# Local attention scores as quadrant matmuls of two token tiles, with the last attention's weights cast by the scalar engine

## Chip, cores and metric

One core of a Trainium2 chip runs the whole program in one launch. The metric is the device time of that launch in microseconds (us), as the median of several runs.

## What is computed

The input `X` is 4 x 512 x 128. Four parts follow each other, each over 4 batches of 512 tokens (the first attention is causal and has one head, the last has 8 heads and no mask). In the second part, two layers deep, each layer's attention is local:

```python
h = shift_token(x)
q, k, v = jnp.split(h @ wqkv, 3, axis=-1)        # 8 heads of 64
q = l2norm(q) * qs
k = l2norm(k) * ksc
q, k = rotary_xpos(q, k)
# windows of 64 tokens; each looks at the window before and at itself
sim = jnp.einsum('bhwid,bhwjd->bhwij', bq * 8.0, look_around(bk))
mask = (i < j) | (i > j + WINDOW) | (j == -1)
attn = jax.nn.softmax(jnp.where(mask, -jnp.finfo(sim.dtype).max, sim), axis=-1)
out = jnp.einsum('bhwij,bhwjd->bhwid', attn, look_around(bv))
x = x + out @ wo
...                                               # layer norm, gated GELU, residual
```

The last part's weights `w_gate`, `w_up` and `w_down` are int32 and are multiplied by 1/127.

## The kernel before

Each engine runs an order of its own, written out as a string in `ORDER`: a letter is a kind of work (`CODES` lists them), and its n-th occurrence is the n-th item of that kind. A second string, `BANKS`, gives each job of TensorE one of 7 PSUM banks. A job on TensorE waits until the bank's former job has been read, and counts up `bank_filled`; the scalar and vector engines wait for that count (`ring.filled`) and count up `act_used` and `dve_used`. Three buffers named `weights` hold the exponentials of softmax tiles of all attentions. So the tables set the order, and semaphores set the time.

The local part has 16 units `u`: 2 layers x 4 batches x 2 halves of the heads (4 heads each). A unit has 4 token tiles of 128 tokens, so 64 tiles `T` in all. The steps of one tile are:

- `wQK`: split matmuls for queries and keys (high and low parts, three matmuls through L216 to L218), sums of squares (ScalarE L725, VectorE L954), rotation (VectorE L965 and L972 `rot_b`, GpSimd L545 adds), `wNORM` and `wNA` (GpSimd, the last L571).
- `wQT`: TensorE transposes `rot` (L1204). ScalarE copies the keys into `KT` (L747) and the queries into `QBD` with two copies of 64 partitions (L745, L746). `QBD` is block diagonal: the queries of head 0 of a pair in its upper rows, of head 1 in its lower rows, zeros elsewhere. GpSimd clears it once at the start (L514).
- `wS`: two mask matmuls in bf16 (L1214), then four fp32 matmuls `QBD` x `KT` (L1220), one for each window `w` and head pair `p`, 128 rows, 128 columns, all in one bank.
- `wE`: VectorE's maxima (L979 `wnegmax`), four exponentials on ScalarE (L683). `wI`: reciprocal (L987) and the multiply by it on GpSimd (L577). `wTR`: four transposes (L1228), copied to `wT` (L756, two buffers).
- `wAV`: eight fp32 matmuls of `wT` with `V` (L1245), each on 64 of the 128 array columns, head 0 and head 1 in turn; they fill half a bank. ScalarE casts the high part to `OTH` (L762), VectorE takes the low part `OTL` (L992). `wWO` multiplies these by `wo`.

The last attention's weights come in five parts of 256, 896, 768, 1024 and 384 columns through the `stage` buffer (`aLW`, letter J). For each, VectorE casts the high part (L856) and, for the two integer parts, first converts and scales them (L854, L855). GpSimd subtracts for the low part (L534). Parts are loaded one after the other, each when the former part's low part is done.

The L1245 and L1220 matmuls are fp32: the profile has two records of each, two LDWEIGHTS and two MATMUL.

## Time and profile before

| | us |
|---|---|
| median of 3 runs | 749.66 (749.49 to 749.85) |
| profiled execution | 750.74 |
| its span (first to last instruction) | 748.7 |
| TensorE busy (share) | 703.5 (94%) |
| VectorE busy | 601.8 (80%) |
| ScalarE busy | 568.5 (76%) |
| GpSimd busy | 506.6 (68%) |

Busy times are unions over the run. A TensorE record is longer than the time until the next one starts, since matmuls are pipelined: what a group costs is the distance from its first start to the start of what follows. The chain is the work that ended last, followed back from the end: an operation on it delayed the end, one off it didn't. The share of an engine in it is not evenly spread over the run.

### The profile page before, as it was taken

What the parts mean: (1) busy time and instruction counts of PE and PEld (TensorE: products, weight loads), DVE (VectorE), ACT (ScalarE), POOL (GpSimd) and SP (SyncE); (2) the same over time, 40 slices, a digit from 0 to 9 for tenths busy, and PEclk for the clock granted to TensorE, in tenths of its full rate; (3) what the DMA queues carried; (4) which work ended last, traced back from release to release, by engine and by line L of the source; (5) the groups of instructions that cost most, each with busy time, mean ns of one, the idle gap of its engine ahead of it and who ended that gap; (6) DMA issues with size and microseconds to landing.
All of it is one profiled execution on the core that took longest, in us unless ns stands there. A gap on an engine that the chain in (4) does not pass through costs nothing.

```text
span 748.7 us, 15685 instructions
## 1 busy us (share of the span) xinstructions
PE 703.5 (94%) x5368; PEld 602.9 (81%) x5368; DVE 601.8 (80%) x1362; ACT 568.5 (76%) x1599; POOL 506.6 (68%) x621
## 2 busy tenths in 40 slices
PE   5578999998999999999999999999999999999997
PEld 4466787877788787877788988888888988898886
DVE  6969788687787887998887778788877879888775
ACT  5568888998889898797977967766667756776664
POOL 5978878888889889899868455444554445444452
PEclk9679999999999999999999999999999999999999
DMA  7300001001000000210000000000000000000000
GB/s 219 96 23 1 23 2 28 18 2 43 8 26 23 23 22 23 68 40 23 22 2 22 1 1 2 0 1 16 0 2 1 16 0 2 1 2 15 1 0 15
DMA packets 14990, 15.60 MB, mean 21 GB/s; under 512 B 1728, under 2 KB 12736, under 8 KB 14912
## 3 DMA queue, kind: packets, MB, share of 16 engines
q1 hardware_dynamic: 14912, 14.61, 6.9%
q8 instruction: 43, 0.70, 0.4%
q14 instruction: 35, 0.29, 0.1%
HBM read 7.26 MB, written 1.05 MB: 11 GB/s over the span
## 4 chain that ended last, share of the span: by engine, by line
PE 65%; POOL 18%; DVE 8%; ACT 5%; issue 3%; DMA 1%; SPq 1%; POOLq 0%; DVEq 0%; ACTq 0%
PE bank L216 14%; PE bank L217 13%; PE bank L218 13%; PE bank L1113 7%; PE bank L1220 4%; POOL rot L545 3%; PE bank L1204 3%; POOL rot L571 3%; PE bank L1245 3%; POOL weights L577 2%; PE bank L1228 2%; PE y_ps L216 1%; POOL w_l L529 1%; PE y_ps L218 1%; PE y_ps L217 1%
## 5 line engine op out<-in xcount | busy, mean ns | idle before, releaser
L583 POOL TENSOR_TENSOR weights<-weights,inv 128x512 f32<-128x512 f32 (+3 forms) x144 | 145.1, 1013 | 129.4 <-DVE inv L901 129.2
L676 ACT ACTIVATE weights<-bank,negmax 128x512 f32<-128x512 f32 (+3 forms) x144 | 97.5, 677 | 36.8 <-DVE negmax L894 20.0
L908 DVE TENSOR_TENSOR WL<-bank,WH 128x512 fp32r<-128x512 f32 (+3 forms) x144 | 94.9, 662 | 16.5 <-ACT WH L699 8.7
L699 ACT CAST WH<-bank 128x512 fp32r<-128x512 f32 (+3 forms) x144 | 82.2, 572 | 30.6 <-PE bank L1113 29.2
L894 DVE TENSOR_REDUCE negmax<-bank 128x1 f32<-128x512 f32 (+3 forms) x144 | 95.0, 660 | 12.4 <-PE bank L218 9.5
L545 POOL TENSOR_TENSOR rot<-rot,rot_b 128x512 f32<-128x512 f32 x64 | 83.6, 1307 | 23.7 <-DVE rot_b L972 23.7
L683 ACT ACTIVATE weights<-bank,wnegmax 128x128 f32<-128x128 f32 x256 | 91.6, 383 | 5.7 <-PE bank L1228 3.0
L1113 PE MATMUL bank<-ident,weights 128*128 128x128 f32 x552 | 84.0, 273 | 0.3 <-ACT weights L676 0.3
L216 PE MATMUL bank<-WH,VH 128*128 128x256 f32 x280 | 80.2, 286 | 0.9 <-DVE WL L908 0.8
L217 PE MATMUL bank<-WL,VH 128*128 128x256 f32 x280 | 79.0, 282 | 0.0
L218 PE MATMUL bank<-WH,VL 128*128 128x256 f32 x280 | 79.0, 282 | 0.0
L577 POOL TENSOR_TENSOR weights<-weights,winv 128x512 f32<-128x512 f32 x64 | 68.3, 1068 | 14.4 <-DVE winv L987 14.4
L1113 PEld LDWEIGHTS bank<-ident,weights 128*128 128x128 f32 x552 | 67.0, 141 | 13.6 <-ACT weights L676 0.8
L571 POOL TENSOR_TENSOR rot<-rot,norm_inv 128x512 f32<-128x512 f32 x64 | 67.8, 1061 | 0.0
L1220 PE MATMUL bank<-KT,QBD 128*128 128x128 f32 x512 | 67.6, 275 | 0.0
L601 POOL TENSOR_TENSOR HL<-gl,HH 128x512 fp32r<-128x512 f32 (+1 forms) x36 | 46.2, 1285 | 24.7 <-DVE gl L941 24.4
L1220 PEld LDWEIGHTS bank<-KT,QBD 128*128 128x128 f32 x512 | 62.2, 192 | 0.7
L954 DVE TENSOR_REDUCE sumsq<-sq 128x8 f32<-128x512 f32 x64 | 43.5, 680 | 19.9 <-ACT sq L725 15.8
L216 PEld LDWEIGHTS bank<-WH,VH 128*128 128x128 f32 x280 | 53.0, 189 | 7.1 <-ACT weights L676 0.9
L683 ACT ACTIVATION_READ_ACCUMULATOR weights<-bank,wnegmax 128x1 f32 x256 | 56.6, 221 | 0.0
L216 PE MATMUL bank<-KH,QH 128*128 128x512 f32 x128 | 55.6, 434 | 0.0
L217 PEld LDWEIGHTS bank<-WL,VH 128*128 128x128 f32 x280 | 53.2, 190 | 1.7
(183 smaller groups left out, 2109.5 us busy)
## 6 DMA issues: line engine op xcount, KB each, us to landing
V<-V SPq DMA_DIRECT2D x32, 192.0 KB, 2.9
V<-l_w_all_in SPq DMA_DIRECT2D x6, 259.5 KB, 3.2
gl<-l_w_all_in SPq DMA_DIRECT2D x6, 259.5 KB, 3.1
x_tok<-l_x_in SPq DMA_DIRECT2D x4, 256.0 KB, 6.2
out_dram<-x_tok SPq DMA_DIRECT2D x4, 256.0 KB, 2.3
KT<-l_rotary_in SPq DMA_DIRECT2D x1, 512.0 KB, 4.3
tables<-l_w_all_in SPq DMA_DIRECT2D x1, 512.0 KB, 3.6
tables<-l_w_all_in SPq DMA_DIRECT2D x1, 448.0 KB, 3.5
```

Source lines behind the costliest of these rows:

```text
L216: nc.tensor.matmul(out, lh, rh, start=start, stop=False)
L217: nc.tensor.matmul(out, lh, rl, start=False, stop=False)
L218: return nc.tensor.matmul(out, ll, rh, start=False, stop=stop)
L545: nc.gpsimd.tensor_tensor(rot[:, i, :], rot[:, i, :], rot_b[:, i % 2, :], ALU.add)\
L571: nc.gpsimd.tensor_tensor(r, r, k, ALU.mult).then_inc(norm_applied, 1)
L583: nc.gpsimd.tensor_tensor(w, w, inv[:, T % 8:T % 8 + 1].to_broadcast([P, n]), ALU.mult)\
L676: nc.scalar.activation(weights[:, k, 0:n], ps[:, 0:n], ACT.Exp, bias=negmax[:, T % 8:T % 8 + 1], accum_out=rowsum[:, T % 8:T % 8 + 1]).the ...
L683: last = nc.scalar.activation(weights[:, k, c * P:(c + 1) * P], ps[:, c * P:(c + 1) * P], ACT.Exp, bias=wnegmax[:, T % 8, c:c + 1], accum_ ...
L894: nc.vector.tensor_reduce(negmax[:, T % 8:T % 8 + 1], bank[:, ring.bank(item), 0:n], AX_X, ALU.max, negate=True).then_inc(max_ready, 1)
L908: nc.vector.tensor_tensor(WL[:, half % 2, 0:n, q:q + P], ps[:, 0:n * P].rearrange("p (k q) -> p k q", q=P), f32(WH[:, half % 2, 0:n, q:q + ...
L1113: last = nc.tensor.transpose(ps[:, k * P:(k + 1) * P], weights[:, slot_of[item], k * P:(k + 1) * P], ident[:])
L1220: last = nc.tensor.matmul(ps[:, c:c + P], QBD[:, T % NQB, p, w, :, :].rearrange("p h q -> p (h q)"), KT[:, u % 2, p, k0:k0 + P], start=Fal ...
```

## The change

- **Scores in pairs.** `wS` still has 64 items. Each now fills its bank with the mask only (one matmul of 512 columns, or two of 256 in the first pair of a unit). The odd item of a pair then waits for the pair's second `wQT` and makes all scores of both token tiles: 16 fp32 matmuls of 64 contraction rows, 64 output rows and 128 columns. Head `h` of a pair picks the row half of the array and the bank, window `w` the column half; the order is (h, w) = (0,0), (1,1), (0,1), (1,0). A bank now holds one head of each pair for two token tiles. The second mask is adapted to that. Whoever reads a bank of the pair waits for the odd item.
- `QBD`, its two copies and its clearing become one copy to `QT`.
- **Values in pairs.** `wAV` has 32 items of 16 matmuls that fill a whole bank, with one cast and one low part each. `wT` gets four buffers.
- **Last weights.** ScalarE casts all five high parts, the integer ones with the scale in the same instruction. The integer parts' low parts are one instruction each on VectorE; GpSimd keeps the other three.
- `ORDER` and `BANKS` are written anew for all engines.

```diff
     "s": ("wS", [(g,) for g in range(NT)]), "e": ("wE", [(g,) for g in range(NT)]),
     "i": ("wI", [(g,) for g in range(NT)]), "r": ("wTR", [(g,) for g in range(NT)]),
...
     "PE": (
-        "NVQKqqSqSqSSppppNQKtqtRqStRqtsqRSRsNOrRVZRQsSsvKtqrtsqtvqRtqrSrsvsvprpsNwvQtKqtrqrtSqRtsqOvRsvZSrVsv"
```

The middle of it:

```diff
+        def wait_last_low(eng, n):
+
+            on_dve = sum(k <= n for k in LW_INTS)
+            if on_dve:
+                eng.wait_ge(lw_low_dve, on_dve)
+            if n + 1 - on_dve:
+                eng.wait_ge(lw_low_pool, n + 1 - on_dve)
...
                     k = 1 + 2 * half
                     nc.gpsimd.memset(f32(WH[:, half, k, 0:P]), 0.0).then_inc(consts_set, 1)
                     nc.gpsimd.memset(f32(WL[:, half, k, 0:P]), 0.0).then_inc(consts_set, 1)
-                nc.gpsimd.memset(QBD[:], 0.0).then_inc(consts_set, 1)
```

```diff
                         act.wait_ge(masks_loaded, 16)
                         nc.scalar.copy(masks[:], mask32).then_inc(consts_ready, 1)
+                    elif kind == "aLW":
+                        n = item[1]
+                        high, _, src, ints = lw_parts[n]
+                        act.wait_ge(lw_loaded, 16 * (n + 1))
+                        act.wait_ge(bank_filled, ring.filled(("wW2", B - 1), ("aQ", B - 1), ("aK", B - 1)))
+                        whole = stage[:, 0:src.shape[1]]
+                        if ints:
+                            nc.scalar.activation(high, whole.bitcast(I32), ACT.Copy, scale=1.0 / 127.0).then_inc(lw_high, 1)
+                        else:
+                            nc.scalar.copy(high, whole).then_inc(lw_high, 1)
...
-                        act.wait_ge(consts_set, 7)
-                        src = ps[:, 0:2 * P].rearrange("p (c w q) -> p c w q", c=2, w=2)
-                        nc.scalar.copy(QBD[0:64, n % NQB, :, :, 0, :], src[0:64])
-                        nc.scalar.copy(QBD[64:128, n % NQB, :, :, 1, :], src[64:128])
+                        nc.scalar.copy(QT[:, n % NQB, :, :], ps[:, 0:2 * P].rearrange("p (c t) -> p c t", c=2))
                         nc.scalar.copy(KT[:, u % 2, :, i * P:(i + 1) * P],
...
-                        nc.scalar.copy(OTH[:, :, t * P:(t + 1) * P],
-                                       ps[:, 0:2 * P].rearrange("p (c t) -> p c t", c=2)).then_inc(act_used, 1)
+                        nc.scalar.copy(OTH[:, :, t * 2 * P:(t + 1) * 2 * P],
+                                       ps.rearrange("p (c t) -> p c t", c=2)).then_inc(act_used, 1)
...
                     elif kind == "aLW":
                         n = item[1]
-                        high, _, src, ints = lw_parts[n]
-                        whole = stage[:, 0:src.shape[1]]
-                        dve.wait_ge(lw_loaded, 16 * (n + 1))
-                        dve.wait_ge(bank_filled, ring.filled(("wW2", B - 1), ("aQ", B - 1), ("aK", B - 1)))
-                        if ints:
-                            link(nc.vector.tensor_copy(whole, whole.bitcast(I32)))
-                            link(nc.vector.tensor_scalar(whole, whole, 1.0 / 127.0, None, ALU.mult))
-                        nc.vector.tensor_copy(high, whole).then_inc(lw_high, 1)
+                        high, low, src, _ = lw_parts[n]
+                        dve.wait_ge(lw_high, n + 1)
+                        nc.vector.scalar_tensor_tensor(low, stage[:, 0:src.shape[1]].bitcast(I32), 1.0 / 127.0, f32(high),
+                                                       ALU.mult, ALU.subtract).then_inc(lw_low_dve, 1)
```

```diff
                     elif kind == "wS":
                         T = item[1]
-                        u, t = T // TU, T % TU
-                        pe.wait_ge(act_used, ring.act[("wQT", u, t)])
+                        u, t = T // TU, T % TU // 2
                         pe.wait_ge(consts_ready, 2)
-                        for w in range(2):
-                            m = 1 if (t == 0 and w == 0) else 2
-                            mask = masks[:, m:m + 1, :].to_broadcast([P, 2, P])
-                            nc.tensor.matmul(ps[:, w * 2 * P:(w + 1) * 2 * P], ident_bf[:], mask,
-                                             start=w == 0, stop=False)
-                        for w in range(2):
-                            k0 = max(2 * t + w - 1, 0) * WIN
-                            for p in range(2):
-                                c = (2 * w + p) * P
-                                last = nc.tensor.matmul(ps[:, c:c + P],
-                                                        QBD[:, T % NQB, p, w, :, :].rearrange("p h q -> p (h q)"),
-                                                        KT[:, u % 2, p, k0:k0 + P], start=False, stop=w == 1 and p == 1)
+                        mask_of = lambda m, n: masks[:, m:m + 1, :].to_broadcast([P, n, P])
+                        if t == 0:
+                            nc.tensor.matmul(ps[:, 0:2 * P], ident_bf[:], mask_of(1, 2), start=True, stop=False)
+                            last = nc.tensor.matmul(ps[:, 2 * P:4 * P], ident_bf[:], mask_of(2, 2), start=False, stop=False)
+                        else:
+                            last = nc.tensor.matmul(ps[:], ident_bf[:], mask_of(2, 4), start=True, stop=False)
+                        if T % 2:
+
+                            pe.wait_ge(act_used, ring.act[("wQT", u, 2 * t + 1)])
+                            for a in range(2):
+                                i = 2 * t + a
+                                for p in range(2):
+                                    c = (2 * a + p) * P
+                                    for h, w in ((0, 0), (1, 1), (0, 1), (1, 0)):
+                                        d, q = slice(h * DH, (h + 1) * DH), slice(w * WIN, (w + 1) * WIN)
+                                        k0 = max(2 * i + w - 1, 0) * WIN
+                                        last = nc.tensor.matmul(bank[q, ring.bank(("wS", T - 1 + h)), c:c + P],
+                                                                QT[d, (NI * u + i) % NQB, p, q],
+                                                                KT[d, u % 2, p, k0:k0 + P], start=False,
+                                                                stop=a == 1 and p == 1)
                         last.then_inc(bank_filled, 1)
                     elif kind == "wTR":
                         T = item[1]
@@ -1230,26 +1253,26 @@
                         last.then_inc(bank_filled, 1)
                     elif kind == "wAV":
                         g = item[1]
-                        u, t = g // TU, g % TU
-                        pe.wait_ge(act_used, ring.act[("wTR", g)])
...
-                                    c = (2 * w + p) * P + h * WIN
-                                    d = (2 * p + h) * DH
-                                    last = nc.tensor.matmul(ps[h * 64:h * 64 + 64, p * P + w * WIN:p * P + (w + 1) * WIN],
-                                                            V[:, u % 2, j, d:d + DH], wT[:, g % 2, c:c + WIN],
-                                                            start=True, stop=True)
+                        for a in range(2):
+                            for w in range(2):
+                                j = max(2 * (2 * t + a) + w - 1, 0)
+                                for p in range(2):
+                                    for h in range(2):
+                                        c = (2 * a + p) * P + w * WIN
+                                        d, o = (2 * p + h) * DH, p * 2 * P + a * P + w * WIN
+                                        last = nc.tensor.matmul(ps[h * DH:(h + 1) * DH, o:o + WIN],
+                                                                V[:, u % 2, j, d:d + DH], wT[:, (2 * g + h) % 4, c:c + WIN],
+                                                                start=True, stop=True)
                         last.then_inc(bank_filled, 1)
```

On TensorE, in the second layer's first half, where one unit's tiles end and the next begin. Before, a tile of values (L1245), transposes of weights (L1228), and a tile of scores (L1220) with its two masks (L1214):

```order
L216 MATMUL bank<-OTH,w_h 128x512
L217 MATMUL bank<-OTL,w_h 128x512
L218 MATMUL bank<-OTH,w_l 128x512
L1245 MATMUL bank<-wT,V 64x64 x8
L1228 MATMUL bank<-ident,weights 128x128 x4
L1245 MATMUL bank<-wT,V 64x64 x8
L1214 MATMUL bank<-masks,ident_bf 128x256 x2
L1220 MATMUL bank<-KT,QBD 128x128 x4
L1245 MATMUL bank<-wT,V 64x64 x8
```

After (L1242 are the quadrant scores, L1268 the values, L1231 the mask, L1251 the transposes of weights, L221 to L223 the split matmuls; this pair's first mask stands ten rows ahead of the second, with nine split matmuls between them):

```order
L221 MATMUL bank<-nH,w_h 85x512
L222 MATMUL bank<-nL,w_h 85x512
L223 MATMUL bank<-nH,w_l 85x512
L1231 MATMUL bank<-masks,ident_bf 128x512
L1242 MATMUL bank<-KT,QT 64x128 x16
L1268 MATMUL bank<-wT,V 64x64 x16
L1251 MATMUL bank<-ident,weights 128x128 x4
```

Scores and values of a tile each stood by themselves; now they stand in blocks for two tiles, and the first bank of the pair is taken earlier than its scores are made.

On ScalarE, behind a unit's last GELU. Before (sq is the sum of squares' input):

```order
L756 COPY wT<-bank 128x512
L683 ACT_TABLE_LOAD
L683 ACTIVATE weights,wrowsum<-bank,wnegmax 128x128 x4
L725 ACTIVATE sq<-bank 128x512
L745 COPY QBD<-bank 64x4x64
L746 COPY QBD<-bank 64x4x64
L747 COPY KT<-bank 128x2x128
L699 CAST WH<-bank 128x3x128
L745 COPY QBD<-bank 64x4x64
L746 COPY QBD<-bank 64x4x64
L747 COPY KT<-bank 128x2x128
```

After:

```order
L775 COPY wT<-bank 128x512
L781 CAST OTH<-bank 128x2x256
L765 COPY QT<-bank 128x256
L766 COPY KT<-bank 128x2x128
L705 ACT_TABLE_LOAD
L705 ACTIVATE weights,wrowsum<-bank,wnegmax 128x128 x4
L747 ACTIVATE sq<-bank 128x512
L775 COPY wT<-bank 128x512
L765 COPY QT<-bank 128x256
L766 COPY KT<-bank 128x2x128
L705 ACTIVATE weights,wrowsum<-bank,wnegmax 128x128 x4
```

One copy less stands in front of each copy to `KT`.

On VectorE, around the third part of the last weights, of 768 integer columns. Before:

```order
L1001 TENSOR_TENSOR xresT<-bank,xresT 128x512
L867 TENSOR_TENSOR x_tok<-bank,x_tok 128x512
L854 CAST tables<-tables 128x768
L855 TENSOR_SCALAR tables<-tables 128x768
L856 CAST w_h<-tables 128x768
L954 TENSOR_REDUCE sumsq<-sq 128x8
L965 TENSOR_TENSOR rot<-bank,tables 128x512
L972 TENSOR_TENSOR rot_b<-bank,tables 128x8x32 x2
L992 TENSOR_TENSOR OTL<-bank,OTH 128x2x128
```

After:

```order
L1007 TENSOR_TENSOR OTL<-bank,OTH 128x2x256
L969 TENSOR_REDUCE sumsq<-sq 128x8
L980 TENSOR_TENSOR rot<-bank,tables 128x512
L987 TENSOR_TENSOR rot_b<-bank,tables 128x8x32 x2
L870 SCALAR_TENSOR_TENSOR w_l<-tables,w_h 128x768
L994 TENSOR_REDUCE wnegmax<-bank 128x4
L969 TENSOR_REDUCE sumsq<-sq 128x8
L980 TENSOR_TENSOR rot<-bank,tables 128x512
```

The conversion, the scaling and the cast, three rows, are gone from here, and the low part, which was GpSimd's, is one row.

## Rows read from the trace of the kernel before

**Rows 1.** the page: busy line of the engines, and the chain by engine
```profile
PE 703.5 (94%) x5368; PEld 602.9 (81%) x5368; DVE 601.8 (80%) x1362; ACT 568.5 (76%) x1599; POOL 506.6 (68%) x621
...
PE 65%; POOL 18%; DVE 8%; ACT 5%; issue 3%; DMA 1%; SPq 1%; POOLq 0%; DVEq 0%; ACTq 0%
```

**Rows 2.** by stretch: length, then busy PE, PEld, DVE, ACT, POOL; clock, DMA, GB/s
```profile
40.00:375.00 335.00, 315.84 (x2712) 263.40 (x2713) 276.76 (x634) 291.46 (x931) 290.65 (x394) 0.99 0.09 23
375.00:749.00 374.00, 367.60 (x2582) 324.07 (x2580) 295.65 (x655) 256.07 (x629) 184.93 (x182) 1.00 0.02 5
```

**Rows 3.** the chain that ended last, shares of 40 to 375 us by line
```profile
by line: PE bank L216 7.4%; PE bank L218 6.3%; PE bank L217 6.3%; POOL rot L571 6.0%; PE bank L1204 5.8%; PE bank L1220 5.8%; POOL rot L545 5.3%; issue 5.2%; POOL weights L577 4.9%; PE bank L1245 3.5%; ACT weights L683 2.6%; POOL HL L601 2.
```

**Rows 4.** TensorE in order of time, merged: start, length, operation, count
```profile
252.37 0.39 PE L218 MATMUL bank<-w_h,hl 128*128 128x512 f32 x1
252.61 0.39 PE L1214 MATMUL bank<-masks,ident_bf 128*128 128x256 bf16 x2
252.84 1.06 PE L1220 MATMUL bank<-KT,QBD 128*128 128x128 f32 x8
253.73 0.60 PE L1204 MATMUL bank<-ident,rot 128*128 128x128 f32 x4
254.17 0.38 PE L1214 MATMUL bank<-masks,ident_bf 128*128 128x256 bf16 x2
...
257.47 0.69 PE L1245 MATMUL bank<-wT,V 128*64 128x64 f32 x16
258.09 0.66 PE L1228 MATMUL bank<-ident,weights 128*128 128x128 f32 x4
258.67 0.69 PE L1245 MATMUL bank<-wT,V 128*64 128x64 f32 x16
```

**Rows 5.** the same view, where two tiles' values follow each other
```profile
168.50 1.15 PE L1245 MATMUL bank<-wT,V 128*64 128x64 f32 x32
169.58 0.66 PE L1228 MATMUL bank<-ident,weights 128*128 128x128 f32 x4
```

**Rows 6.** ScalarE in order of time: the copies of one tile's queries and keys
```profile
208.85 0.37 ACT L745 COPY QBD<-bank 64x256 f32<-64x256 f32 x1 [0.23 <-PE bank L1204]
209.23 0.37 ACT L746 COPY QBD<-bank 64x256 f32<-64x256 f32 x1
```

**Rows 7.** groups by line and shape: busy us, mean ns, idle before
```profile
L908 DVE TENSOR_TENSOR WL<-bank,WH 128x512 fp32r<-128x512 f32 x132 | 89.9, 685 | 15.2 <-ACT WH L699 7.5 <-PE bank L218 5.9 <-ACT OTH L762 0.4
...
L699 ACT CAST WH<-bank 128x512 fp32r<-128x512 f32 x132 | 77.5, 589 | 29.9 <-PE bank L1113 28.6
...
L992 DVE TENSOR_TENSOR OTL<-bank,OTH 128x256 fp32r<-128x256 f32 x64 | 26.5, 415 | 4.6 <-ACT OTH L762 4.0 <-PE bank L1245 0.5
...
L762 ACT CAST OTH<-bank 128x256 fp32r<-128x256 f32 x64 | 24.3, 384 | 12.9 <-PE bank L1245 12.5
```

**Rows 8.** groups by line, VectorE from 295 to 345 us: the last weights
```profile
L856 DVE CAST w_h<-tables 128x896 fp32r<-128x896 f32 (+3 forms) x4 | 3.7, 918 | 0.1
...
L854 DVE CAST tables<-tables 128x768 f32<-128x768 int32 (+1 forms) x2 | 2.2, 1092 | 0.0
...
L855 DVE TENSOR_SCALAR tables<-tables 128x768 f32<-128x768 f32 (+1 forms) x2 | 1.6, 820 | 0.1
...
L856 DVE CAST wqk_h<-tables 128x256 fp32r<-128x256 f32 x1 | 1.5, 1455 | 0.0
```

**Rows 9.** GpSimd in order of time, the start of the run
```profile
11.67 0.73 POOL L522 TENSOR_TENSOR tables<-KT,h_tok 128x256 f32<-128x256 f32 x1 [5.49 <-DMA cols<-l_cols_in]
```

**Rows 10.** the chain from 309 to 335 us: shares, and pieces with start and length
```profile
by line: POOL weights L577 26.0%; POOL w_l L534 24.0%; POOL rot L545 22.6%; POOL rot L571 17.8%; POOL nL L595 4.8%; POOL newton L554 1.3%; issue 1.1%; POOL sumsq L552 1.1%; POOL norm_inv L563 1.0%; POOL norm_inv L553 0.9%; POOL newton L562 
...
315.71 1.00 POOL weights L577
...
318.03 1.31 POOL weights L577
...
320.66 1.80 POOL w_l L534
```

154 lines of the change are left out of this document (79 added, 75 removed).

## The prediction

> **What bounds the kernel now.** I first read the page's busy line and its chain by engine [rows 1]: TensorE is busy 703.5 us of 748.7 and makes 65% of the chain, GpSimd 18%, VectorE 8%, ScalarE 5%. Then the table by stretch [rows 2] splits the run. From 375 us on TensorE is busy 367.6 of 374.0 us, so hardly anything but TensorE work counts there. From 40 to 375 us, where nearly all of the local layers run, no engine leads: TensorE 315.8 of 335, ScalarE 291.5, GpSimd 290.7, VectorE 276.8. The chain of that stretch [rows 3] moves from engine to engine: split matmuls, then GpSimd's rotation and normalisation (6.0% and 5.3%), then scores and transposes. So there an operation that is taken away is worth a part of its length, the part in which its engine is on the chain. I take that part from [rows 1]: TensorE 0.65 x 748.7 / 703.5 = 0.69; VectorE 0.08 x 748.7 / 601.8 = 0.10; ScalarE 0.05 x 748.7 / 568.5 = 0.066. GpSimd is treated by place, below.
>
> **TensorE, scores.** Before, a tile has 4 fp32 matmuls, 8 records, that follow each other every 0.111 us: 0.89 us from 252.84 to 253.73 [rows 4]. Half of each stationary block is zeros. After, a pair of tiles has 16 matmuls, 32 records, on a quarter of the array each, with the same 128 moving columns. One alone would take 2 x 0.111 = 0.22 us. How far quarters overlap no row shows. The nearest row is the values matmul (L1245), which uses halves of the array in turn, with 64 moving columns: a record alone should take half of 0.111, 0.056 us; one tile's 16 records take 0.62 us and two tiles' 32 take 1.08 [rows 4, 5], so 16 more cost 0.46, 0.029 each. That is two at a time. The two records of one fp32 matmul lie behind each other on the same part of the array and can't overlap; the overlap is that of a matmul's second record with the next one's first. Since starts keep the order of the program, I expect the same of quarters: a slot of 0.112 us holds two records, 16 matmuls take 17 slots, 1.90 us. The bounds are 16 x 0.056 = 0.89 (all four quarters at once) and 16 x 0.223 = 3.57 (none).
>
> Each change of the array's division costs too. A tile of values takes 0.62 where the added one took 0.46, so 0.16 more; and the four transposes between two such tiles take 0.58 us, against 0.44 for four behind scores [rows 4], 0.14 more: 0.30 us for each island in another division. The values now come for two tiles at once: 32 islands where there were 64, less four that [rows 5] is one of and that were joined already. 28 x 0.30 = -8.4 us. The scores become 32 islands: 32 x (1.90 + 0.25, since the lone first slot is counted) = 68.8 against 64 x 0.89 = 57.0, +11.8 us. The masks cost the same: two of 256 columns 0.23 us, one of 512 columns 0.24 [rows 4]. **TensorE's sum is +3.4 us, at 0.69 +2.4 us.** The waste of the zeros is not won back; it goes from empty rows into waiting slots.
>
> A sentence on the Trainium skill: "TensorE: Matmul & The Clock Gate", Part 3 (packing small matmuls) says that tiles of the array run concurrently, the group taking about one matmul's time plus some 4 ns for each further tile. By that rule all four quarters overlap, and the scores are the rival "four at once" below.
>
> **ScalarE.** Before, each tile's queries are two copies of 64 partitions, each holding the engine for 0.38 us: the second starts at 209.23, the first at 208.85 [rows 6]. After, one copy of 128 partitions and the same 256 columns, as the keys' copy: -0.38 x 64 = -24.3 us. The values' cast: 64 x 0.384 = 24.3 become 32 casts of a full bank, each as L699's, 0.589 [rows 7]: 18.8, -5.5 us. It gains the five weight casts, 3328 columns in all; at 0.589 us for 512 that is +3.8 us. Sum -26.0 us, at 0.066 **-1.7 us**. Between 0 (other engines set the pace) and 0.10 of them, VectorE's share: 0 to -2.6.
>
> **VectorE.** The values' lows: 64 x 0.415 = 26.5 become 32 x 0.685 (L908's form) = 21.9 [rows 7], -4.6. The last attention's weights: 3.7 + 2.2 + 1.6 + 1.5 = 9.0 us go away [rows 8]. The two integer lows come in, 1152 columns in one pass with a multiply; by L908's 0.685 for 512, 1.5 us. Sum -12.1, at 0.10 **-1.2 us**. Who waits for these casts is GpSimd.
>
> **GpSimd.** Its clearing of QBD goes. Behind it GpSimd stands 5.49 us until the tables' transfer lands at 11.67 [rows 9], so this brings nothing. From 309 to 335 us the chain is GpSimd's almost alone: weights 26.0%, w_l 24.0%, rot 22.6% and 17.8% [rows 10]. Two lows leave that queue, the one of 768 columns (1.80 us in the chain) and the one of 384 (by its columns about 1.0): -2.8 us [rows 10]. Beside VectorE's casts from SBUF to SBUF GpSimd's own operations are longer: the multiply of weights takes 1.31 us at 318.03 and 1.00 at 315.71 [rows 10]. Beside the casts stand four GpSimd rows; about 0.3 each gives back 1.2 us. Sum -4.0. VectorE is busy there nearly as much; between -4.0 and -1.5 I take **-4.0 us**, since the chain stays on GpSimd through all of these rows.
>
> The Trainium skill, "SBUF — State Buffer", section "Who interferes with whom", says that a VectorE instruction in a two-port mode, and one with two SBUF inputs against a GpSimd reader, shuts GpSimd out for its whole length. By it the new integer lows, with two SBUF inputs, would take back the 1.2 us and a little more, and the term would be -2.5 in place of -4.0.
>
> **Orders.** All five tables are new. What this does alone no row prices; I take 0 and keep 5 us to either side, a quarter of TensorE's idle time in the stretch (335.0 - 315.8 = 19.2) [rows 2].
>
> **Sum:** 2.4 - 1.7 - 1.2 - 4.0 = -4.5 us. The profiled execution, 750.74 us with a span of 748.7, would become 746.2. It lies 1.1 above the median of the runs, 749.66, and these I expect at **745.2 us**. With the bounds of the single terms and the orders: 738 to 752.
>
> **Rivals.**
> Four at once. If all quarters overlap, a pair's scores take 0.89 us in place of 1.90, 32 us less TensorE work. Of the stretch's chain [rows 3] the listed TensorE rows make 35%; with the shorter ones I take 0.42: -13 us, 732. For it: different quarters share neither weights nor partitions. Against: a matmul's two records go to the same quarter, and starts keep their order (two at a time in [rows 4, 5]). Chance 0.12.
>
> One at a time. Until now only column halves are used together; no row shows two row halves at once. If they wait for each other, a pair takes 3.57, +53 us of TensorE work. TensorE's idle time hides at most 19 of it: some 780 us. Chance 0.06.
>
> **The pair as a wait (slower).** All 16 quarters stand behind the copy of the pair's second queries and keys, and both tiles' maxima and exponentials behind the last of them. The first tile's bank is held from its mask to then; at the place shown in the order nine 512-column matmuls lie between, 9 x 0.24 = 2.1 us, one of seven banks. The first tile's way (maximum, exponentials, weights by GpSimd, transpose) starts later by one GpSimd step at least, 1.06 us (weights 1.00 in [rows 10]). GpSimd is idle 335.0 - 290.7 = 44 us of the stretch and TensorE 19, so there is some cover, and other units' work stands between. From 4.5 / 32 = 0.14 us per pair that isn't covered the change brings nothing; at 0.4 us per pair it costs 12.8 - 4.5 = +8: 753 us. For it: GpSimd's rotation and normalisation have 11% of the chain here and ScalarE's exponentials 2.6% [rows 3], so the loop from rotation to scores is late at times already. Chance 0.22.
>
> Nothing to measure. Relief and islands cancel, as ScalarE's share of the chain is small and GpSimd's gain is taken up by the next wait, VectorE: 749.5. Chance 0.08.
>
> **How the numbers follow.** Forecast case 0.52, four at once 0.12, pair wait 0.22, one at a time 0.06, nothing 0.08. A measurement of this kernel can tell about 0.2%, 1.5 us, from no change. Faster: 0.12 and 0.48 of the forecast case, 0.60. Same: 0.08 and 0.04 of the forecast case, its edge: 0.12. Slower: 0.28. The range is 731 to 757: it takes in four at once and the pair wait up to 0.4 us and a little more, and leaves out one at a time and the tails.
>
> **What would show it.** In the profile after, scores as x32 lasting 1.90 us from first to last record (0.9 or 3.6 are the rivals), islands of values x32 at 1.08; ScalarE's busy time down by some 26 us, VectorE's by 12, GpSimd's by 4 and the clearing; GpSimd's rows beside the weight casts back at 1.0; TensorE's idle time from 40 to 375 us not above 19. If TensorE's matmuls wait longer for ScalarE's KT or weights than now, the pair wait has come. I am wrong if quarters overlap otherwise than halves, or if the new orders alone move more than 5 us.

## The result and the profile after

The changed kernel takes 733.15 us (median of 4 runs, 732.45 to 733.46), the one before 749.75 beside it (749.49 to 749.87). The ratio is 0.9778, 95% interval 0.9761 to 0.9795: 16.6 us less, 2.2%. Forecast was 745.2. The profiled executions, 750.74 and 732.45, lie 18.3 apart, so the stretches read from them below add up to more than 16.6.

The page after, busy line and chain by engine, as in [rows 1]:

```profile
PE 680.6 (93%) x5848; PEld 569.7 (78%) x5848; DVE 592.1 (81%) x1323; ACT 541.2 (74%) x1508; POOL 500.3 (69%) x618
...
PE 70%; DVE 12%; POOL 8%; ACT 6%; issue 4%; DMA 0%; DVEq 0%; POOLq 0%; ACTq 0%
```

By stretch, as in [rows 2] (length; busy PE, PEld, DVE, ACT, POOL; clock, DMA, GB/s):

```profile
40.00:375.00 335.00, 310.18 (x3227) 244.24 (x3228) 279.76 (x622) 278.35 (x872) 298.17 (x402) 0.98 0.09 23
375.00:730.00 355.00, 348.06 (x2537) 308.40 (x2535) 280.62 (x623) 241.02 (x592) 174.22 (x173) 1.00 0.02 5
```

TensorE's busy time fell by 22.9 us, where +3.4 was forecast. ScalarE's fell by 27.3 (forecast 26.0), VectorE's by 9.7 (12.1), GpSimd's by 6.3, of which its clearing of `QBD` was 1.8. GpSimd's part of the chain went from 18% to 8%. Over these two stretches the granted clock is 0.98 and 1.00 of full, 0.99 and 1.00 before [rows 2], so it is no part of the gain.

TensorE in order of time around one pair of tiles, to be held against [rows 4] (start, length, operation, count):

```profile
158.23 0.28 PE L1228 MATMUL bank<-masks,ident_bf 128*128 128x256 bf16 x1
158.35 0.27 PE L1229 MATMUL bank<-masks,ident_bf 128*128 128x256 bf16 x1
158.56 1.10 PE L1242 MATMUL bank<-KT,QT 64*64 64x128 f32 x32
159.59 0.50 PE L221 MATMUL bank<-HH,w_h 128*128 128x512 f32 x1
```

This is the line that decides the prediction. From the first of the 32 score records to the next work pass 1.03 us. Inside, the 32 starts cover 0.835 us: four records, one for each quarter of the array, start within 20 ns, the next four 0.16 us behind them, and every further four 0.11 us behind the four ahead. All four quarters run together. The forecast had two.

Groups by line and shape (busy us, mean ns, idle before), for the second look at the terms:

```profile
L1268 PE MATMUL bank<-wT,V 128*64 128x64 f32 x1024 | 36.9, 225 | 0.4 <-DVE rot_b L987 0.4
L1242 PE MATMUL bank<-KT,QT 64*64 64x128 f32 x1024 | 35.3, 275 | 0.0
...
L765 ACT COPY QT<-bank 128x256 f32<-128x256 f32 x64 | 25.6, 400 | 12.4 <-PE bank L1220 11.6 <-PE bank L1242 0.6
L1007 DVE TENSOR_TENSOR OTL<-bank,OTH 128x512 fp32r<-128x512 f32 x32 | 21.8, 681 | 3.7 <-ACT OTH L781 3.7
L781 ACT CAST OTH<-bank 128x512 fp32r<-128x512 f32 x32 | 19.1, 597 | 17.1 <-PE bank L1268 17.0
```

And the same groups of the kernel before, which the rows ahead don't have:

```profile
L1220 PE MATMUL bank<-KT,QBD 128*128 128x128 f32 x512 | 67.6, 275 | 0.0
...
L1245 PE MATMUL bank<-wT,V 128*64 128x64 f32 x1024 | 43.2, 228 | 1.0 <-DVE rot_b L972 0.5 <-ACT wT L756 0.3
```

Scores went from 67.6 to 35.3 us busy, values from 43.2 to 36.9, since they come for two tiles at once. The chain from 309 to 335 us, which was GpSimd's almost alone in [rows 10], after:

```profile
by line: issue 10.4%; PE bank L221 8.2%; DVE w_l L870 6.6%; DVE HH L953 5.8%; ACT weights L705 5.5%; PE bank L223 5.5%; PE bank L222 5.4%; DVE rot_b L987 5.4%; ACT L800 4.9%; DVE sumsq L969 4.9%; PE bank L1268 4.2%; PE bank L1242 4.0%; ACT 
```

**Where the gain comes from.** Cut both runs at the first and the last score matmul. Between them lie (same columns as above) in the kernel before

```profile
47.53:435.94 388.41, 369.25 (x3197) 310.82 (x3196) 319.42 (x732) 333.99 (x1062) 321.82 (x430) 1.00 0.08 20
```

and in the changed one

```profile
50.03:420.09 370.06, 347.12 (x3680) 277.58 (x3679) 304.40 (x679) 306.28 (x967) 315.88 (x428) 0.99 0.08 22
```

The stretch is 18.35 us shorter; all that lies outside it took 360.3 us before and 360.3 after. So the whole gain lies where the local scores are made. TensorE does 22.1 us less there and stands idle 22.9 us where it stood 19.2. From 47 to 433 us what it waits for longest in sum is now VectorE's `tokbuf`, 7.2 us where it was 1.9.

### The profile page after: what moved, and what is told of

Same layout as the page of the kernel before. It is cut to its first block, busy times and chain, and to the rows that moved or that the text cites. A ratio compares the mean times of both kernels' runs of the same rounds, so it can differ in the third digit from the quotient of the medians.

```text
span 730.4 us, 16442 instructions
## 1 busy us (share of the span) xinstructions
PE 680.6 (93%) x5848; PEld 569.7 (78%) x5848; DVE 592.1 (81%) x1323; ACT 541.2 (74%) x1508; POOL 500.3 (69%) x618
## 3 DMA queue, kind: packets, MB, share of 16 engines
HBM read 7.26 MB, written 1.05 MB: 11 GB/s over the span
## 4 chain that ended last, share of the span: by engine, by line
PE 70%; DVE 12%; POOL 8%; ACT 6%; issue 4%; DMA 0%; DVEq 0%; POOLq 0%; ACTq 0%
PE bank L221 15%; PE bank L223 14%; PE bank L222 14%; PE bank L1129 8%; PE bank L1268 3%; PE bank L1242 3%; PE bank L1251 2%; PE bank L1220 2%; ACT weights L705 2%; POOL rot L557 2%; DVE rot_b L987 2%; PE y_ps L221 2%; DVE sumsq L969 1%; PE y_ps L223 1%; PE y_ps L222 1%
## 5 line engine op out<-in xcount | busy, mean ns | idle before, releaser
L595 POOL TENSOR_TENSOR weights<-weights,inv 128x512 f32<-128x512 f32 (+3 forms) x144 | 143.4, 1006 | 124.2 <-DVE inv L916 124.0
L557 POOL TENSOR_TENSOR rot<-rot,rot_b 128x512 f32<-128x512 f32 x64 | 82.1, 1282 | 14.8 <-DVE rot_b L987 14.5
L221 PE MATMUL bank<-WH,VH 128*128 128x256 f32 x280 | 81.8, 292 | 0.7 <-DVE WL L923 0.7
L223 PE MATMUL bank<-WH,VL 128*128 128x256 f32 x280 | 79.5, 284 | 0.0
L583 POOL TENSOR_TENSOR rot<-rot,norm_inv 128x512 f32<-128x512 f32 x64 | 67.6, 1056 | 0.0
L221 PE MATMUL bank<-KH,QH 128*128 128x512 f32 x128 | 57.6, 450 | 0.0
L221 PEld LDWEIGHTS bank<-WH,VH 128*128 128x128 f32 x280 | 53.9, 192 | 4.1 <-ACT WH L721 0.9
L221 PE MATMUL bank<-w_h,hh 128*128 128x256 f32 (+1 forms) x128 | 52.1, 407 | 4.5 <-ACT weights L705 1.9
L969 DVE TENSOR_REDUCE sumsq<-sq 128x8 f32<-128x512 f32 x64 | 43.4, 678 | 13.8 <-ACT sq L747 10.1
L223 PEld LDWEIGHTS bank<-WH,VL 128*128 128x128 f32 x280 | 53.9, 192 | 0.0
```

The costliest lines, as they stand in the source:

```text
L221: nc.tensor.matmul(out, lh, rh, start=start, stop=False)
L223: return nc.tensor.matmul(out, ll, rh, start=False, stop=stop)
L557: nc.gpsimd.tensor_tensor(rot[:, i, :], rot[:, i, :], rot_b[:, i % 2, :], ALU.add)\
L583: nc.gpsimd.tensor_tensor(r, r, k, ALU.mult).then_inc(norm_applied, 1)
L595: nc.gpsimd.tensor_tensor(w, w, inv[:, T % 8:T % 8 + 1].to_broadcast([P, n]), ALU.mult)\
```

## The experiments

The theories: **T1**, the overlap of the quarters saves TensorE's time, and this is most of the gain. **T2**, ScalarE, VectorE and GpSimd are relieved, TensorE's saving is worth little. **T3**, the new orders carry the gain. All times stand against 733.15 (changed) or about 749.7 (before).

### How many quarters run together

`q_two`, the quarters of one diagonal first, then those of the other (written here as nested loops):

```diff
-for a in range(2):
-    for p in range(2):
-        for h, w in ((0, 0), (1, 1), (0, 1), (1, 0)):
+for g in (((0, 0), (1, 1)), ((0, 1), (1, 0))):
+    for a in range(2):
+        for p in range(2):
+            for h, w in g:
```

> The changed kernel with the 16 score matmuls of a head in another order: first the eight of the quadrant pair on one diagonal, alternating, then the eight of the other diagonal, so that never more than two quadrants are in turn. In the changed kernel a pair's 32 records start within 0.84 us, in fours 109 ns apart. If a quadrant's next matmul needs 0.11 us and only different quadrants overlap, two at a time give 16 steps of 0.109 = 1.75 us for a pair, 0.9 us more than now, times 32 pairs = 28 us more of TensorE. Theory T1 (the overlap of four quarters, priced at 0.4 to 0.7 of TensorE's time, is most of the gain): 744 to 753 us. Rival T2 (the relief of ScalarE, VectorE and GpSimd under the new orders is the gain, TensorE's saving little): 733 to 737 us.

`q_one`, `for h, w in (...)` as the outermost loop, so that a quarter's four matmuls stand in a row:

> The changed kernel with each quadrant's four matmuls of a head in a row, one quadrant after the other. If matmuls overlap only across quadrants, a pair takes 32 steps of 0.109 = 3.5 us, save for the three borders between quadrants, 2.6 us more than now and 84 us more for 32 pairs. With so much more TensorE becomes nearly all of the path, so T1 gives 795 to 815 us. T2 (TensorE's saving has little price until TensorE is full; the profile has about 50 us of it not busy): 765 to 790 us. A third way, that the quadrants' order in the program doesn't matter because TensorE takes matmuls of other quadrants ahead: 733 us here and in the run before.

Measured: **744.64** (ratio to before 0.9931 [0.9914, 0.9947]) and **772.08** (1.0300 [1.0284, 1.0316]). TensorE in order of time in the one and in the other:

```profile
161.50 1.59 PE L1239 MATMUL bank<-KT,QT 64*64 64x128 f32 x32
163.03 0.50 PE L221 MATMUL bank<-HH,w_h 128*128 128x512 f32 x1
```

```profile
170.31 2.56 PE L1239 MATMUL bank<-KT,QT 64*64 64x128 f32 x32
172.80 0.50 PE L221 MATMUL bank<-HH,w_h 128*128 128x512 f32 x1
```

The same 32 records take 1.03, 1.53 or 2.49 us to the next work, by their order alone. Overlap is a matter of which quarters are next in the program. It isn't quite that simple, though: I expected 1.75 and 3.5. In both runs records of the next quarters start within 10 ns of one of the quarters ahead, where a quarter's block ends, so some of the next block runs beside the last of this one. The group's busy time is 35.3, 50.9 and 82.0 us. That is 15.6 us more for 11.5 us of time, a price of 0.74 (time gained or lost for each us of an engine's work), and 46.7 for 38.9, 0.83. T1 holds, T2 as the whole story falls.

### Each part undone in the changed kernel

`full_blocks`: scores as before in size, 8 matmuls over the whole array, in the pair's place.

```diff
-for h, w in ((0, 0), (1, 1), (0, 1), (1, 0)):
-    ... nc.tensor.matmul(bank[q, ring.bank(("wS", T - 1 + h)), c:c + P],
-            QT[d, (NI * u + i) % NQB, p, q], KT[d, u % 2, p, k0:k0 + P], ...)
+    ... nc.tensor.matmul(bank[:, ring.bank(("wS", T - 1 + a)), c:c + P],
+            QT[:, (NI * u + 2 * t + a) % NQB, p, :], KT[:, u % 2, p, k0:k0 + P], ...)
```

> The changed kernel with its orders, its one copy of Q and its weights' casts, but the scores of a pair as before in size: 8 matmuls of 128x128 by 128 columns a head pair, two heads' values mixed in each since Q isn't spread over a block-diagonal tile (scores are therefore other numbers; every size and wait stays). By the kernel before these take 1.78 us for a pair where the quadrants take 0.84 to 0.87, so 29 us more of TensorE. T1, at 0.4 to 0.7 of that: 745 to 753 us, near the kernel before. T2: 733 to 738 us. T3 (the new orders alone carry the gain): 733 to 735 us.

`two_copies`:

```diff
-nc.scalar.copy(QT[:, n % NQB, :, :], ps[:, 0:2 * P]...)
+nc.scalar.copy(QT[0:64, n % NQB, :, :], src[0:64])
+nc.scalar.copy(QT[64:128, n % NQB, :, :], src[64:128])
```

> The changed kernel with each PSUM tile of Q copied by ScalarE in two halves of 64 partitions, as before, instead of in one copy of 128: 64 more copies of about 0.38 us, 24 us more of ScalarE. T1 prices ScalarE at its share of the chain, 6%: +1.6 us, 734 to 736 us. T2 (ScalarE's relief is the main part of the gain): 741 to 748 us.

Measured: **746.84** (0.9965 [0.9952, 0.9978]) and **743.59** (0.9914 [0.9897, 0.9931]). The blocks' group is busy 62.4 us, 27.1 more, but TensorE as a whole only 19.1 more (699.7 for 680.6), since the change of division at both ends of a block goes too: behind the last score the next work starts 0.03 us later in place of 0.20. 19.1 us for 13.7 us of time is a price of 0.72, at the upper end of what T1 had. The second copy is the surprise: 24.4 us more of ScalarE (565.6 for 541.2) cost 10.4, a price of 0.43 where the share of the chain says 0.06 (0.33 if ScalarE's time is counted from start to start, 32.0 us more). TensorE's waits over the local stretch, in the changed kernel:

```profile
PE bank L221 <- ACT weights L705: 1.9, 3, 0.7
...
PE bank L221 <- ACT KT L766: 0.5, 2, 0.3
```

and with two copies:

```profile
PE bank L221 <- ACT weights L705: 3.6, 5, 0.9
PE bank L221 <- ACT KT L768: 2.9, 4, 1.0
```

In sum TensorE waits 12.4 us for ScalarE in place of 6.1. The work behind the copies (keys, exponentials) comes later by a copy each time, and ScalarE's share of the chain rises to 10%. A share read from the chain of one run is no price for making an engine's work longer. (It isn't steady either: `b_half_scores` below takes the time of the kernel before, and GpSimd has 14% of its chain for 18%.)

`full_blocks_two_copies` makes both edits:

> The changed kernel with both costs of before given back: scores as 8 matmuls of 128x128 by 128 columns a head pair (two heads' values mixed in each, so the scores are other numbers, every size and wait stays) and Q copied in two halves of 64 partitions. What is left of the change are the orders of the engines and the casts of the last attention's weights. The blocks alone cost 13.7 us, the second copy alone 10.4. If the two prices add (A: each engine holds up the other's work at other places): 733.2 + 24.1 = 757 us, 755 to 759, slower than the kernel before, and the new orders are then no gain by themselves but a loss of some 7 us, bought for engines with less work. If they share the same waits (B: whoever is late hides the other), 747 to 751 us, and orders and weights together are worth about nothing. If the orders and the weights carried a gain (C): under 746 us.

Measured: **756.21** (1.0081 [1.0065, 1.0096]). 23.1 us against 13.7 + 10.4 = 24.1: the prices add (A). With the old work in scores and Q the changed kernel is slower than the one before.

`lw_old` gives the last weights back to VectorE and GpSimd; `lw_old_early` is the same with their items earlier in the two orders.

```diff
-# ScalarE: nc.scalar.activation(high, whole.bitcast(I32), ACT.Copy, scale=1.0 / 127.0) or nc.scalar.copy(high, whole)
-# VectorE: nc.vector.scalar_tensor_tensor(low, stage.bitcast(I32), 1.0 / 127.0, high, ALU.mult, ALU.subtract)
+# VectorE: tensor_copy and tensor_scalar (integer parts), then nc.vector.tensor_copy(high, whole); lows all on GpSimd
```

> The changed kernel with the last attention's weights prepared as before: VectorE casts and scales them (two integer ones with two more passes), GpSimd makes all the lows, and their places in the orders of the two engines are earlier by a few steps. That gives VectorE about 10 us and GpSimd about 6 us back and takes ScalarE's few us of casts away. Theory T1 (scores and Q's copy are the gain; the weights at a small price): 733 to 736 us. Rival (the weights' move is a third or more of the gain, since it lies in the stretch where VectorE and GpSimd are at nine tenths): 739 to 745 us. Below 732 us would say that the casts cost more on ScalarE, which has a price of 0.43 in this stretch, than they give back on VectorE.

> The run with the last weights prepared as before (VectorE casts and scales, GpSimd makes the lows) took 746.4 us, 13.2 more than the changed kernel, and its trace shows the fourth part's cast on VectorE at 339 us although its data had landed long before: its place in VectorE's order came late, and the last low was done at 348 us instead of 331. Here the same work stands earlier, the casts of the integer parts at the places that their lows have in the changed kernel, the others 7 items or more earlier than in that run. If the 13 us were the place (P): 735 to 739 us. If they are the work itself (W: 10 us more of VectorE and 6 of GpSimd in the stretch where both are at nine tenths): 743 to 748 us.

Measured: **746.40** (0.9952 [0.9935, 0.9968]) and **745.18** (0.9943 [0.9925, 0.9960]): 13.2 and 12.0 us, in W's range. But W's reason, 10 us more of VectorE's work, isn't there: VectorE's busy time is 593.3 in `lw_old_early` for 592.1. What the time went into shows in the longest wait of TensorE from 280 to 390 us, in `lw_old_early`:

```profile
PE bank L1208 <- POOL rot L577: 8.4, 2, 4.4
```

The transposes of the queries wait for GpSimd's normalisation, which stands behind a low that waits for VectorE's cast. The same wait is 0.5 us in the changed kernel. So it is a queue behind a waiting item, at places that I chose, rather than VectorE's work.

A part of the 12.0 us is the clock. TensorE in `lw_old_early` stands 4.38 us until 336.55, and in the stretch around the end of this wait (columns as in [rows 2]) the granted clock is at its lower level, 1.2 GHz:

```profile
335.60:342.40 6.80, 5.85 (x24) 5.04 (x25) 2.44 (x11) 2.32 (x5) 6.80 (x7) 0.50 0.22 58
```

It is there from 304.9 to 308.3 us too. From first to last score matmul:

```profile
50.53:432.49 381.96, 350.98 (x3680) 280.57 (x3679) 305.58 (x687) 303.29 (x962) 317.25 (x429) 0.98 0.08 22
```

Against the changed kernel this is 11.9 us longer: 8.0 us more idle, and 3.9 us more busy with the same matmuls. The changed kernel has no such stretch between 63.7 and 729 us.

### The same amounts taken out of the kernel before

`b_one_copy` leaves out the first Q copy; `b_half_scores` halves the columns of the score matmuls; `b_half_count` leaves out half of the matmuls:

```diff
-nc.scalar.copy(QBD[0:64, n % NQB, :, :, 0, :], src[0:64])        # b_one_copy
```

```diff
-KT[:, u % 2, p, k0:k0 + P]                                        # b_half_scores
+KT[:, u % 2, p, k0:k0 + P // 2]
```

```diff
-for p in range(2):                                                # b_half_count
+for p in range(1):
```

> The kernel before with only the second of its two copies of each Q tile (the first, of the upper 64 partitions into the block-diagonal tile, is left out, so those rows stay zero and half of the heads' local scores are the mask's alone): 64 copies of 0.38 us less on ScalarE, 24 us, in the old orders. If ScalarE's price of 0.43, found in the changed kernel, holds here: 739 to 741 us. If it holds only in the new orders, which lean on a ScalarE that is ahead, and the share of the chain (6.6%) is right here: 747 to 749 us.

> The kernel before with the local scores' matmuls over 64 of their 128 columns of keys (the other half of each score block is left to the mask alone): the same 1024 matmul records, half as long, so about 28 us less of TensorE in the old orders, which is about what the quadrants take away. At the price of 0.5 that the blocks had in the changed kernel: 735 to 737 us. At the share of the chain of 0.69: 729 to 732 us. If TensorE's time is worth little as long as ScalarE, VectorE and GpSimd stay as they are (they set the first half): 744 to 748 us.

> The kernel before with half of its local score matmuls: of the two pairs of heads of each token tile only the first is multiplied (the other's score blocks hold the mask alone). Halving the columns had changed nothing, since each record still started 112 ns after the last, the time of its weights' load; halving their number must take away 256 records of 112 ns, 29 us of TensorE, about what the quadrants take away, in the old orders. At the price of 0.5 that the same 27 us had in the changed kernel: 735 to 737 us. If the old orders can't use it, as they could not use 24 us less of ScalarE (748.6 us): 745 to 748 us.

Measured: **748.58** (0.9978 [0.9969, 0.9987]), **749.30** (0.9994 [0.9984, 1.0003]) and **745.58** (0.9941 [0.9923, 0.9960]).

The second is a failed experiment with something in it. TensorE in order of time, and the weight loads of the group, there:

```profile
159.39 1.00 PE L1220 MATMUL bank<-KT,QBD 128*128 128x64 f32 x8
160.21 0.47 PE L216 MATMUL bank<-w_h,hh 128*128 128x512 f32 x1
```

```profile
L1220 PEld LDWEIGHTS bank<-KT,QBD 128*128 128x128 f32 x512 | 62.2, 192 | 0.7
```

Eight records with 64 columns take 0.82 us to the next work, with 128 columns 0.89 [rows 4]; inside, the starts stay 0.112 us apart. The loads of the stationary blocks are busy 62.2 us in both kernels and the group's own busy time fell only from 67.6 to 64.2. It took little off TensorE (2.2 us of its busy time), so it says nothing of its price. `b_half_count` does (28.5 us less in the group, 25.4 of TensorE's whole busy time): 4.1 us, a price of 0.14 to 0.16; its runs spread from 743.5 to 746.5. And 23.4 us of ScalarE's copies (16.7 of its whole busy time) gave 1.2 to 1.4 us, 0.05 to 0.08, about what the chain's share had said.

`b_two` takes both of these out:

> The kernel before, its orders and its last weights as they are, with the two reliefs together that were tried alone: half of the score matmuls left out (29 us of TensorE; alone 745.6 us) and one of the two Q copies left out (24 us of ScalarE; alone 748.6). The kernel with the weights' change added too ran 749.9, but that change alone had cost 8.8 us in the old orders. If the two reliefs add: 749.7 - 4.1 - 1.4 = 744 us. If each was held by the other and they release each other: 736 to 741 us. In the changed kernel undoing the same two cost 23 us, so a gain under 9 says that the old orders can't use them.

Measured: **740.98** (0.9882 [0.9866, 0.9899]). 8.7 us, more than 5.5: the two release each other a little, but the same parts were worth 23.1 in the changed kernel.

### Is it GpSimd

`b_pool` and `a_pool` halve GpSimd's normalisation, in the kernel before and in the changed one:

```diff
-nc.gpsimd.tensor_tensor(r, r, k, ALU.mult)
+nc.gpsimd.tensor_tensor(r[:, 0:4], r[:, 0:4], k[:, 0:4], ALU.mult)
```

> The kernel before with GpSimd's scaling of the rotated queries and keys by their norm cut to the first 4 of 8 heads of each tile (the others go on unscaled): 64 operations of 1.06 us halved, some 30 us less of GpSimd. In the old orders TensorE's transposes of the queries wait for just this operation 11 times, 6.5 us in sum, and with half of the score matmuls left out still 12 times, 9.6 us, while the changed kernel waits 3 times, 2.1 us. If GpSimd at nine tenths is what kept the old orders from using less of TensorE and ScalarE: 730 to 739 us. If it is as insensitive as these: 745 to 749 us.

> The changed kernel with the same cut of GpSimd's scaling to 4 of 8 heads (the others go on unscaled), some 30 us less of GpSimd. If GpSimd's time has a price like TensorE's and ScalarE's in the new orders (0.4 to 0.55): 717 to 721 us. If the new orders took GpSimd off the path (8% of the chain against 14%): 730 to 733 us.

Measured: **743.98** (0.9922 [0.9907, 0.9937]) and **727.03** (0.9695 [0.9681, 0.9710]). GpSimd's busy time fell by 28.3 and 27.5 us, for 5.7 and 6.1 us of time: 0.20 and 0.22, the same in both. Neither expectation held. GpSimd's price doesn't tell the old orders from the new. Whether the old orders could use less of TensorE and ScalarE if GpSimd had less to do as well is not shown: the three omissions together were not run.

### Orders and work, crossed

`orders_alone` joins the edits of `full_blocks_two_copies` and `lw_old_early`. `b_lw` puts the weights' change alone into the kernel before; `b_all_three` adds the two omissions of `b_two`. `b_lw_early` and `b_all_early` are these two with the weights' items earlier in the orders.

> The changed kernel with all three of its parts undone in work: scores as 8 blocks of 128x128 a pair (two heads' values mixed), Q in two copies, the last weights cast and scaled by VectorE with their lows on GpSimd, at the earlier places. What is left of the change is the orders of the four engines. Undone singly the parts cost 13.7, 10.4 and 12.0 us, the first two together 23.1. If they go on adding: 733.2 + 23.1 + 12.0 = 768 us, that is 18 us slower than the kernel before whose orders were made for this work. If the waits are shared: 756 to 762 us. If the new orders hold a gain of their own: under 750 us.

> The kernel before with the change to the last attention's weights alone: ScalarE casts and scales, VectorE makes the two integer lows, GpSimd the other three; ScalarE's new items are put into its old order near the places of VectorE's old casts, everything else stays. If the weights' move is worth as much by itself as undoing it cost in the changed kernel when its places were good, and places matter (each part waits for the staging tile that the part ahead of it frees): 745 to 750 us. If it is worth the whole 13 us: 736 to 740 us. If the casts, late in ScalarE's old order, hold the chain of parts: 750 to 756 us.

> The kernel before with all three reliefs and its own orders: the weights' change as in the run beside it, one of the two Q copies left out (24 us of ScalarE), and half of the score matmuls left out (29 us of TensorE). Engines' work is then nearly that of the changed kernel, the order of it is the old one. If the reliefs are worth something only together (one engine's slack needs the other's): 733 to 740 us. If the new orders are what makes them worth something (O): 743 to 748 us, little under the sum of the single runs' gains.

> The kernel before with the last weights' change alone, as in the run that took 758.4 us, but with ScalarE's casts 10 to 18 items earlier in its old order, VectorE's lows 7 and 18 earlier and GpSimd's lows 5 to 12 earlier. In that run the casts stood at 307, 325, 332, 343 and 364 us where VectorE's had stood at 298, 306, 316, 326 and 333, and TensorE waited once, 6.7 us, for a copy of K on ScalarE behind them. If the 8.8 us were that wait (places): 745 to 750 us. If ScalarE as the third engine of the chain is itself the cost in the old orders: 753 to 759 us.

> All three reliefs in the old orders, with the weights' items at the earlier places: the weights' change, one of the two Q copies left out and half of the score matmuls left out. The two reliefs without the weights' change ran 741.0 us. Engines' work is now nearly that of the changed kernel, which takes 733.2. If the orders are worth something for this work (O): 737 to 742 us, the rest of 4 to 9 us is theirs. If the reliefs alone are the whole gain (R): 732 to 736 us. If the items still stand in the way: over 744 us.

Measured: `orders_alone` **770.35** (1.0269 [1.0251, 1.0287]), `b_lw` **758.43** (1.0118 [1.0102, 1.0134]), `b_all_three` **749.92** (0.9999 [0.9989, 1.0010]), `b_lw_early` **756.37** (1.0085 [1.0068, 1.0102]), `b_all_early` **746.98** (0.9960 [0.9945, 0.9974]).

| work | orders of before, single tiles | orders of after, pairs of tiles |
|---|---|---|
| all as before | 749.7 | 770.4 |
| scores and Q relieved | 741.0 | 745.2 |
| weights' change only | 756.4 | 756.2 |
| all three | 747.0 | 733.2 |

Three things are to be read from it. Relief in scores and Q is worth 8.7 and 9.4 us on the left, 25.2 and 23.0 on the right. The weights' change costs 6.7 and 6.0 on the left, and brings 14.2 and 12.0 on the right. And each of the two works, all old and all new, is fastest in the orders that were made for it: with the old work the new orders lose 20.6 us, with the new work they win 13.8. On the left both reliefs are omissions, and the values are not joined in pairs. TensorE's busy time comes out alike (679.0 and 680.6), but ScalarE's is 553.8 on the left for 541.2. So a part of the 13.8 is work and not orders: the joining of the values (6.3 us of TensorE's busy time, 5.2 of ScalarE's, 4.7 of VectorE's), which wasn't tried apart, and the smaller relief of ScalarE.

The weights' rows carry a doubt. Where they are foreign to an order I chose their places by hand. In `b_lw` one wait of TensorE behind ScalarE is most of the loss of 8.8 us:

```profile
PE bank L219 <- ACT KT L768: 6.7, 1, 6.7
```

and with the items earlier it is gone, but another stands there (both runs also have a stretch of 6.8 us at 1.2 GHz after 318 us, where the kernel before has none, and 2.0 and 2.8 us more of TensorE's busy time between first and last score):

```profile
PE bank L1221 <- POOL rot L582: 4.4, 2, 4.2
```

Four placements, in both directions, all cost 6 to 13 us. What the weights' change would be worth in orders made anew for each case stays open.

## Why the prediction was wrong

**The step that failed** is the one on TensorE's scores: "I expect the same of quarters: a slot of 0.112 us holds two records, 16 matmuls take 17 slots, 1.90 us." They take 0.835 us from first to last start (the lower bound that I gave was 0.89), and a slot holds four. The reading of the values matmul as "two at a time" was right for halves, but it was carried over from two halves to four quarters. There are only two column halves to use, so two is all that this row could show. What it could have shown is how they overlap. I had taken the overlap to be that of a matmul's second record with the next one's first; then the first record of a tile would start alone. In the trace of the kernel before two records start within 20 ns at 257.47 us, no other starts for 0.1 us, and from then on two start every 0.058 us: the first records of two matmuls on different halves start together. The same on quarters gives four. The argument that a matmul's second record waits for its first holds in both cases and bounds each quarter at one record in 0.11 us, not the array. The rule of the Trainium skill that the prediction named ("TensorE: Matmul & The Clock Gate", Part 3) says that the tiles run concurrently, with some 4 ns for each further one; the trace agrees that they do, with 5 to 8 ns between the four starts.

**TensorE's sum** was +3.4 us and came to -22.9 in the page. The rival "four at once" had -29. The islands were 6.3 us in the values' group for a forecast of 8.4. With -22.9 in its place the prediction's own sum would be -22.7 us, 6.1 more than measured, so its prices or its GpSimd term were too large as well; which, these runs don't separate.

**ScalarE** was right in its sum (-27.3 for -26.0) and, for the kernel before, in price: 1.2 to 1.4 us for 23.4 us of copies by themselves, 0.05 to 0.08 where I had 0.066. The copies alone were taken too small, at 0.38 us each. ScalarE in order of time after, against [rows 6]:

```profile
307.90 0.40 ACT L765 COPY QT<-bank 128x256 f32<-128x256 f32 x1
308.15 0.42 ACT L766 COPY KT<-bank 128x256 f32<-128x256 f32 x1
308.42 0.90 ACT L643 ACTIVATE w_h<-tables 128x768 fp32r<-128x768 int32 x1
```

The copies of 64 partitions started 0.38 us apart; behind one of 128 partitions the next work starts 0.26 us later. From the first query copy to the keys' copy it is 0.76 us before and 0.26 after, 31.8 us in all for a forecast of 24.3, and 32.0 us more in `two_copies`.

In the changed kernel the second copy has a price of 0.43. Each price belongs to one set of orders and one direction, and the runs don't part the two: work of TensorE and ScalarE was taken away in the old orders only and added in the new ones only. GpSimd's, taken away in both, had the same price.

**VectorE** -9.7 for -12.1. The lows of the values are as forecast, 26.5 to 21.8. The two integer lows were mis-sized, 1.5 us for 2.83 measured (VectorE in order of time, after):

```profile
310.01 1.11 DVE L870 SCALAR_TENSOR_TENSOR w_l<-tables,w_h 128x768 fp32r<-128x768 int32 x1
...
329.07 1.72 DVE L870 SCALAR_TENSOR_TENSOR w_l<-tables,w_h 128x384 fp32r<-128x384 int32 x1
```

The second, with half the columns of the first, took longer. GpSimd in order of time beside the two:

```profile
309.26 1.05 POOL L589 TENSOR_TENSOR weights<-weights,winv 128x512 f32<-128x512 f32 x1
310.26 1.99 POOL L607 TENSOR_TENSOR nL<-h_tok,nH 128x512 fp32r<-128x512 f32 x1
```

```profile
329.09 1.29 POOL L613 TENSOR_TENSOR HL<-gl,HH 128x512 fp32r<-128x512 f32 x1
330.33 1.36 POOL L583 TENSOR_TENSOR rot<-rot,norm_inv 128x512 f32<-128x512 f32 x1
```

Either one waits for the other: beside the first low GpSimd's subtraction takes 1.99 us where the same operation of the kernel before (L595) takes 1.29 at 325.65; the second low itself lasts past the end of GpSimd's 1.29 and the next operation takes 1.36 in place of 1.05. That is 0.7 us lost on GpSimd beside the first low. Beside the second it is 0.3 us on GpSimd and, by an estimate from the first low's 1.11 us for twice the columns, some 1.2 on VectorE. The Trainium skill, "SBUF — State Buffer", section "Who interferes with whom", has VectorE with two SBUF inputs and a GpSimd reader exclude each other; the trace agrees.

**GpSimd.** The stretch from 309 to 335 us did leave GpSimd, as the chain above shows. Its multiply of weights is back at 1.05 us, as forecast, and the new lows took 1.0 us of its time (0.7 and 0.3), most of the 1.2 that this was to give, as the prediction's sentence on the Trainium skill had it. Whether -4.0 or -2.5 us is nearer can't be told, as the term was never alone.

**Orders** were taken as 0 with 5 us to either side. This is the second step that failed, since that range is too narrow by far: with all the old work the new orders (with pairs and a placement of mine) cost 20.6 us, with all the new work they are worth up to 13.8. So both signs that the prediction named for being wrong have come.

**The rivals.** "Four at once" is what happened, and its 732 is within 1.2 us of the time. Its working was right in the overlap and not in the price: 0.42 of TensorE's saving lies between 0.14, measured in the old orders, and 0.72 to 0.83 in the new. That its time came out so near is luck in part. The pair as a wait (slower) did not come: TensorE's waits for ScalarE rose from 4.6 to 6.1 us only. TensorE's idle time from 40 to 375 us rose to 24.8, above the 19 that was to be its limit, so a part of the saving went into waits.

**What is shown and what isn't.** Shown: the four-quarter overlap and its price in the changed kernel; that ScalarE's relief has a real price there; that the orders and the work belong together. Undone one by one, the three parts cost 13.7, 10.4 and 12.0 us, more in sum than the 16.6 that the change brings, so no part has a share of the gain by itself. T1 is right that undoing the overlap takes away most of the gain, and T3 that without the new orders the relief brings only 9 us; neither is the cause by itself. Which engine's order makes the difference was not tried, since the orders of the engines depend on each other through the banks.

## What to carry to other kernels

Look at how many parts of the array an existing pattern can use before taking it as a limit for a finer one, and order matmuls so that neighbours in the program lie on different quarters. Price an edit at the margin and not by shares of one chain: in this kernel, with orders written out by hand, work taken away brought little (0.05 to 0.22 of it) as long as the orders stayed, and work added to the orders made for less cost 0.4 to 0.8 of its length. So judge such a change only with its own orders, and expect that a single part of it, tried alone, can look useless or harmful. And where an added wait stops TensorE for microseconds, look at the granted clock behind it before putting the whole loss down to the wait.

## Not expected of the hardware

- fp32 matmuls of 64x64 with 128 columns on four quarters: four records in some 0.11 us, the first records of four matmuls within 20 ns. On one quarter at a time the same 32 starts take 2.3 us, with an overlap at the border of two quarters' blocks that lets later records start beside earlier ones.
- A full 128x128 fp32 stationary block with 64 moving columns in place of 128: the records stay 0.112 us apart, the loads are busy 62.2 us either way. Fewer columns saved nothing, fewer matmuls did.
- Two ScalarE copies of 64 partitions and 256 columns start 0.38 us apart; behind a copy of 128 partitions and the same columns the next work starts after 0.26 us.
- The integer low of 384 columns took 1.72 us beside a GpSimd operation and that of 768 columns 1.11, with GpSimd's 0.7 us longer: once VectorE pays, once GpSimd. In the first case the two records start 0.02 us apart, VectorE's first, so these rows don't tell what decides.
